# GpSimd's tensor-scalar operations with two steps instead of one, and new instruction orders, in a vision-tower kernel on eight cores

## The chip, the cores and the metric

The kernel runs on the eight cores of one Trainium2 chip, four images to a core. Nothing is exchanged between the cores. The metric is the device time in microseconds of the slowest core, over a whole execution; a profiled execution also has a span, from the first to the last instruction on a core.

## The reference

One transformer layer behind a patch tokenizer, for 32 images of 3 x 336 x 336, so 441 tokens of 256 features an image:

```python
h = tok(x, W, b)                       # 16 x 16 patches, 768 -> 256
z = layernorm(h)
adj = knn_adjacency(z, 32)             # the 32 nearest other tokens of each token
q, k, v = split(z @ Wqkv)              # 8 heads of 64
dots = where(adj, q @ k.T * 64 ** -0.5, -inf)
h = h + (softmax(dots) @ v) @ Wout + bout
z2 = layernorm(h)
fx = z2 @ W_fx + b_fx                  # 8 heads of 64
sw = softmax(((z2 @ W_x + b_x) @ W_slice + b_slice) / clip(temp))   # 64 slices a head
token = (fx.T @ sw) / (sw.sum(tokens) + 1e-5)
token = softmax(q(token) @ k(token).T * 64 ** -0.5) @ v(token)
h = h + (token spread back by sw) @ W_out + b_out
```

## The kernel before

Every f32 factor of a large product is split into a high f16 part and a low one (`x - high`), and a product is three f16 matmuls (high x high, low x high, high x low; lines 610 to 612 hold the helper). So each tensor that goes into a product is copied to f16 by ScalarE (`high_...`) and the rest is subtracted out by VectorE or GpSimd (`low_...`).

The attention of an image is done in 14 steps; a step is two tiles of 128 query rows by 441 keys. For a step (i, s), image i: TensorE forms `scores`; VectorE's `row_minima` (line 1916) scales and masks them into `probs` and finds each row's extreme; ScalarE's `exps` (line 1375) takes exponentials and row sums; VectorE's `recips` (line 1924) takes the reciprocals `rec`; GpSimd's `scale_probs` (line 2560) multiplies both tiles by them; ScalarE's `high_parts` (line 1385) makes the f16 copy in `parts`; GpSimd's `low_parts` (line 2569) subtracts it; SyncE's `turn` (lines 430 and 433) has a DMA transpose `parts` into `probsT`; TensorE's `pv` multiplies with the values. `probs` and `parts` have two buffers each, by the step's number: `row_minima` of step s waits for `low_parts` of step s - 2, and `high_parts` of step s for the transfer of step s - 2. The normalised tokens, `z_parts`, and the slice weights, `sw_hl`, are turned by DMA in the same way (`turn_z1`, `turn_z2`, `turn_sw`), so SyncE's queue carries all loads, turnings and stores.

Around the attention GpSimd also does `low_patches` (the low part of the patches that SyncE's `load` brings), the statistics of the layer norms (`root1`, `root2`: variance plus epsilon into `rstd`, a power, two small products into `nb`), `z1_low` and `z2_low`, `bias_h` and `bias_h2`, and the slice weights (`slice_weights` with `lrec`, `low_sw`). VectorE also does the neighbour search (`neighbours`), the token sums (`tok`), and much of the second half.

Each engine has one program of such calls, written out one by one in an order that a search found; an engine waits on semaphores at its next call and passes nothing by. Work of up to three images is interleaved this way: while the attention of image i runs, the tokenizer and neighbour search of image i + 1 and the second half of image i - 1 go in between. Two lists, `FRONT_SLOTS` and `REST_SLOTS`, give the order in which PSUM banks are used.

Of the kernel before, what the change touches and what calls it, by code (L numbers as in the profile page):

```python
# [100 lines left out]
class Ring:  # L101
# [35 lines left out]
    ("x2", 0, 0), ("gram", 0, 0), ("gram", 0, 1), ("k", 0, 0), ("k", 0, 1), ("gram", 0, 2), ("tok", 1, 1),  # L137
# [13 lines left out]
    ("proj", 0, 3), ("logit", 0, 0), ("logit", 0, 1), ("fx", 0, 0), ("fx", 0, 1), ("fx", 0, 2), ("logit", 0, 2),  # L151
    ("logit", 0, 3), ("fx", 0, 3), ("pv", 1, 0), ("token", 0, 0), ("token", 0, 1), ("tokenT", 0, 0), ("tokenQ", 0, 0),
    ("pv", 1, 1), ("s2", 0, 0), ("attnT", 0, 0), ("blend", 0, 0), ("mix", 0, 0), ("mix", 0, 1), ("out", 0, 0),
    ("out", 0, 1), ("out", 0, 2), ("pv", 1, 2), ("pv", 1, 3), ("out", 0, 3), ("proj", 1, 0), ("proj", 1, 1),
    ("proj", 1, 2), ("proj", 1, 3), ("logit", 1, 0), ("logit", 1, 1), ("fx", 1, 0), ("fx", 1, 1), ("fx", 1, 2),
    ("logit", 1, 2), ("logit", 1, 3), ("fx", 1, 3), ("pv", 2, 0), ("token", 1, 0), ("token", 1, 1), ("tokenT", 1, 0),
    ("tokenQ", 1, 0), ("pv", 2, 1), ("s2", 1, 0), ("attnT", 1, 0), ("pv", 2, 2), ("blend", 1, 0), ("mix", 1, 0),
    ("mix", 1, 1), ("out", 1, 0), ("out", 1, 1), ("out", 1, 2), ("out", 1, 3), ("pv", 2, 3), ("proj", 2, 0),
    ("proj", 2, 1), ("proj", 2, 2), ("proj", 2, 3), ("logit", 2, 0), ("logit", 2, 1), ("pv", 3, 0), ("proj", 3, 0),
    ("fx", 2, 0), ("logit", 2, 2), ("logit", 2, 3), ("fx", 2, 1), ("pv", 3, 1), ("proj", 3, 1), ("fx", 2, 2),  # L160
    ("fx", 2, 3), ("token", 2, 0), ("token", 2, 1), ("tokenT", 2, 0), ("tokenQ", 2, 0), ("logit", 3, 0),
    ("logit", 3, 1), ("s2", 2, 0), ("pv", 3, 2), ("pv", 3, 3), ("proj", 3, 2), ("proj", 3, 3), ("fx", 3, 0),
    ("fx", 3, 1), ("attnT", 2, 0), ("blend", 2, 0), ("mix", 2, 0), ("mix", 2, 1), ("logit", 3, 2), ("logit", 3, 3),
# [8 lines left out]
def build(nc, xt, wtok, btok, wqkv, wout, bout, wfx, bfx, wxT, bx, wslice, bslice, temp,  # L172
# [5 lines left out]
    with ctx:  # L178
# [205 lines left out]
        def _(sp):  # L384
# [110 lines left out]
            turn_z1(1, 0)  # L495
            turn(0, 0)
            turn(0, 1)
            load(2, 0)
# [3 lines left out]
            load(2, 1)  # L502
# [3 lines left out]
            load(2, 2)  # L506
# [8 lines left out]
            turn(1, 1)  # L515
            turn(1, 2)
            turn(1, 3)
            load(2, 3)
            turn_z2(0, 0)
            turn(1, 4)  # L520
            load(3, 0)
            turn_z2(0, 1)
            load(3, 1)
            turn_z1(2, 0)
            turn_z1(2, 1)
            turn_sw(0, 0)
            turn(1, 5)
            turn_sw(0, 1)
            turn(1, 6)
            turn(1, 7)  # L530
            turn(1, 8)
            turn(1, 9)
            turn(1, 10)
            turn(1, 11)
            turn_sw(0, 2)
            turn_sw(0, 3)
            turn(1, 12)
            turn(1, 13)
            load(3, 2)
            store(0, 0)  # L540
            turn(2, 0)
            store(0, 1)
            turn(2, 1)
            load(3, 3)
            turn(2, 2)
            turn_z2(1, 0)
            turn(2, 3)
            turn(2, 4)
            turn_z2(1, 1)
            turn_z1(3, 0)  # L550
            turn_z1(3, 1)
            turn(2, 5)
# [3 lines left out]
            turn_sw(1, 0)  # L556
            turn_sw(1, 1)
            turn_sw(1, 2)
            turn(2, 9)
            turn(2, 10)  # L560
# [3 lines left out]
            turn(2, 13)  # L564
            store(1, 0)
            store(1, 1)
            turn(3, 0)
            turn(3, 1)
            turn(3, 2)
            turn_z2(2, 0)  # L570
            turn(3, 3)
# [4 lines left out]
            turn(3, 7)  # L576
            turn_sw(2, 0)
            turn(3, 8)
            turn_sw(2, 1)
            turn_sw(2, 2)  # L580
            turn(3, 9)
# [3 lines left out]
            turn(3, 12)  # L585
            turn_sw(2, 3)
            turn(3, 13)
            turn_z2(3, 1)
            store(2, 0)
            turn_sw(3, 0)  # L590
            store(2, 1)
            turn_sw(3, 1)
            turn_sw(3, 2)
            turn_sw(3, 3)
            store(3, 0)
# [4 lines left out]
        def _(pe):  # L600
# [276 lines left out]
            def fxs(i, t):  # L877
                ffn_in(i, "fx", wfx_h, wfx_l, ones_fx, t)
# [115 lines left out]
            qk(0, "k", 1)  # L994
            gram(0, 2)
            tok(1, 1)
# [4 lines left out]
            tok(1, 2)  # L1001
            scores(0, 0)
            scores(0, 1)
            tok(1, 3)
            qk(0, "q", 2)
            qk(0, "k", 2)
            vals(0, 0)
            vals(0, 1)
            scores(0, 2)
            scores(0, 3)  # L1010
            scores(0, 4)
            vals(0, 2)
            vals(0, 3)
            qk(0, "k", 3)
            scores(0, 5)
            qk(0, "q", 3)
            scores(0, 6)
            norms(1)
# [3 lines left out]
            scores(0, 7)  # L1022
            scores(0, 8)
            qk(1, "q", 0)
            qk(1, "q", 1)
            scores(0, 9)
            pv(0, 0)
            qk(1, "k", 1)
            pv(0, 1)
            scores(0, 10)  # L1030
            scores(0, 11)
            gram(1, 2)
            scores(0, 12)
            gram(1, 3)
            scores(0, 13)
            scores(1, 0)
            qk(1, "q", 2)
            scores(1, 1)
            pv(0, 2)
            qk(1, "q", 3)  # L1040
            scores(1, 2)
            vals(1, 0)
            pv(0, 3)
            scores(1, 3)
            scores(1, 4)
            proj(0, 0)
            proj(0, 1)
            proj(0, 2)
            proj(0, 3)
            tok(2, 0)  # L1050
            scores(1, 5)
            tok(2, 1)
            qk(1, "k", 2)
            scores(1, 6)
            vals(1, 1)
            scores(1, 7)
            tok(2, 2)
            tok(2, 3)
            logits(0, 0)
            vals(1, 2)  # L1060
            scores(1, 8)
            logits(0, 1)
            vals(1, 3)
            qk(1, "k", 3)
            fxs(0, 0)
            fxs(0, 1)
            fxs(0, 2)
            scores(1, 9)
            logits(0, 2)
            norms(2)  # L1070
# [3 lines left out]
            fxs(0, 3)  # L1074
            qk(2, "q", 0)
            pv(1, 0)
            gram(2, 2)
            gram(2, 3)
            tokens(0, 0)
            tokens(0, 1)  # L1080
            qk(2, "q", 1)
            scores(1, 10)
            scores(1, 11)
            token_tr(0)
            qk(2, "k", 0)
            qk(2, "k", 1)
            token_q(0)
            pv(1, 1)
            token_scores(0)
            scores(1, 12)  # L1090
            scores(1, 13)
            qk(2, "k", 2)
            qk(2, "q", 2)
            attn_tr(0)
            qk(2, "k", 3)
            blend(0)
            mixes(0, 0)
            mixes(0, 1)
            qk(2, "q", 3)
            scores(2, 0)  # L1100
            scores(2, 1)
            outputs(0, 0)
            outputs(0, 1)
            outputs(0, 2)
            scores(2, 2)
            scores(2, 3)
            pv(1, 2)
            pv(1, 3)
            outputs(0, 3)
            scores(2, 4)  # L1110
            proj(1, 0)
            proj(1, 1)
            tok(3, 0)
            proj(1, 2)
            proj(1, 3)
            tok(3, 1)
            vals(2, 0)
            scores(2, 5)
            vals(2, 1)
            vals(2, 2)  # L1120
            vals(2, 3)
# [4 lines left out]
            scores(2, 6)  # L1126
            fxs(1, 0)
            fxs(1, 1)
            scores(2, 7)
            scores(2, 8)  # L1130
            norms(3)
            fxs(1, 2)
            logits(1, 2)
            logits(1, 3)
            fxs(1, 3)
            pv(2, 0)
            scores(2, 9)
            gram(3, 0)
            gram(3, 1)
            qk(3, "k", 0)  # L1140
            qk(3, "k", 1)
            tokens(1, 0)
            tokens(1, 1)
            scores(2, 10)
            scores(2, 11)
            token_tr(1)
            gram(3, 2)
            qk(3, "q", 0)
            token_q(1)
            pv(2, 1)  # L1150
            qk(3, "q", 1)
            token_scores(1)
            gram(3, 3)
            scores(2, 12)
            scores(2, 13)
            qk(3, "k", 2)
            scores(3, 0)
            qk(3, "q", 2)
            attn_tr(1)
            pv(2, 2)  # L1160
            blend(1)
# [3 lines left out]
            qk(3, "k", 3)  # L1165
            qk(3, "q", 3)
            outputs(1, 0)
            outputs(1, 1)
            scores(3, 2)
            outputs(1, 2)  # L1170
            outputs(1, 3)
            pv(2, 3)
            scores(3, 3)
            scores(3, 4)
            proj(2, 0)
            proj(2, 1)
            proj(2, 2)
            proj(2, 3)
            vals(3, 0)
            scores(3, 5)  # L1180
            scores(3, 6)
            vals(3, 1)
            vals(3, 2)
            vals(3, 3)
            scores(3, 7)
            logits(2, 0)
            scores(3, 8)
            logits(2, 1)
            pv(3, 0)
            scores(3, 9)  # L1190
            proj(3, 0)
            fxs(2, 0)
            logits(2, 2)
            logits(2, 3)
            scores(3, 10)
            fxs(2, 1)
            pv(3, 1)
            scores(3, 11)
            scores(3, 12)
            proj(3, 1)  # L1200
            fxs(2, 2)
            fxs(2, 3)
            tokens(2, 0)
            tokens(2, 1)
# [1667 lines left out]
```

## Time and profile before

| | us |
|---|---|
| median of three runs | 505.44 (504.67 to 508.64) |
| the profiled execution's own time | 503.91 |
| its span, slowest core | 501.9 |
| spans of the eight cores | 498.3 to 501.9 |

In the rows below the engines are PE (TensorE's matmuls), PEld (its weight loads), DVE (VectorE), ACT (ScalarE), POOL (GpSimd) and SP (SyncE; SPq its queue of DMA issues). A letter L with a number is a line of the kernel. A busy time is the sum over an engine's instructions without waits, register and semaphore work; an arrow behind an idle time names what ended it. Times of a timeline or a chain are counted from the start of the span.

### The profile page before, as it was taken

Reading aid. Unit: us, or ns where it says so; the run is one execution under the profiler, and the core shown is the slowest. Engines: PE = TensorE matmul, PEld = TensorE weight load, DVE = VectorE, ACT = ScalarE, POOL = GpSimd, SP = SyncE. Lnnn points to the kernel's source line nnn. Section 1 sums busy time; section 2 is a strip of 40 time slices with the busy share of each in tenths; the row PEclk is TensorE's granted clock in tenths of the full one; section 3 lists DMA queues with packets and bytes.
Section 4 is the critical chain, followed back from the end, with each engine's and each line's share of the span. In section 5 each row is a group of like instructions: output and inputs, shape, how many; then the busy total and the mean of one; then the engine's idle time right before and its main releaser. Section 6 shows DMA issues by size and latency. Waiting matters only on the chain.

```text
span 501.9 us, 8900 instructions; the slowest of 8 cores (498.3 to 501.9 us)
## 1 busy us (share of the span) xinstructions
PE 365.2 (73%) x2888; PEld 216.9 (43%) x2888; DVE 297.5 (59%) x829; ACT 265.9 (53%) x573; POOL 403.9 (80%) x422
## 2 busy tenths in 40 slices
PE   4857946756567697777779786698597685597875
PEld 1634722222235463443437543345363443274644
DVE  1439974467665456778575754779476563453532
ACT  3154656555565657466457565466346754624221
POOL 4345999988898999989989999998899999945400
PEclk9789996978878989999999999989978889788969
DMA  5495016635343562743356415553345364441141
GB/s 154 100 276 182 2 21 138 130 80 137 74 75 73 116 133 42 116 104 88 63 139 107 99 39 96 111 99 79 85 107 96 59 106 105 98 83 22 41 71 36
DMA packets 153261, 47.44 MB, mean 95 GB/s; under 512 B 139676, under 2 KB 151680, under 8 KB 153216
## 3 DMA queue, kind: packets, MB, share of 16 engines
q1 hardware_dynamic: 153216, 46.88, 43.7%
q8 instruction: 23, 0.38, 0.3%
q14 instruction: 22, 0.18, 0.1%
HBM read 12.03 MB, written 1.81 MB: 28 GB/s over the span
## 4 chain that ended last, share of the span: by engine, by line
POOL 58%; PE 14%; issue 12%; DVE 7%; DMA 4%; ACT 3%; SPq 1%; DVEq 0%; ACTq 0%; POOLq 0%
POOL probs L2560 23%; POOL parts L2569 16%; POOL patches_l L2511 3%; DVE probs L1916 3%; POOL z_parts L2576 2%; POOL rstd L2520 2%; POOL sw L2597 2%; PE rest L610 2%; POOL sw_hl L2604 2%; PE rest L611 2%; PE rest L612 2%; POOL nb L2523 2%; PE rest L960 1%; DMA patches<-xt 1%; DMA identb_s<-identb 1%
## 5 line engine op out<-in xcount | busy, mean ns | idle before, releaser
L2560 POOL TENSOR_SCALAR probs<-probs,rec 128x441 f32<-128x441 f32 x112 | 154.5, 1395 | 18.7 <-DVE rec L1924 18.6
L2569 POOL TENSOR_TENSOR parts<-probs,parts 128x441 f16<-128x441 f32 x112 | 112.4, 1034 | 1.0
L1385 ACT ACTIVATE parts<-probs 128x441 f16<-128x441 f32 x112 | 63.2, 574 | 75.0 <-POOL probs L2560 72.8
L1916 DVE CUSTOM_DVE_ANT_0 probs<-scores,mask 128x441 f32<-128x441 f32 x112 | 64.5, 615 | 54.4 <-POOL parts L2569 51.7
L1375 ACT ACTIVATE probs<-probs,nmx 128x441 f32<-128x441 f32 x112 | 73.0, 654 | 38.0 <-DVE nmx L1916 37.7
L2511 POOL TENSOR_TENSOR patches_l<-patches,patches_h 128x768 f16<-128x768 f32 x16 | 26.4, 1658 | 25.9 <-ACT patches_h L1287 25.9
L610 PE MATMUL front<-wtok_h,patches_h 128*128 128x256 f16 x96 | 29.2, 304 | 13.5 <-POOL patches_l L2511 9.7
L770 PE MATMUL scores<-k_h,q_h 64*128 64x441 f16 x48 | 18.2, 379 | 28.0 <-DVE nmx L1916 23.0
L1885 DVE MATCH_REPLACE8 score<-top,score 128x441 f32<-128x441 f32 x64 | 38.1, 603 | 0.0
L1883 DVE MAX8 top<-score 128x8 f32<-128x441 f32 x64 | 36.1, 606 | 0.1
L610 PE MATMUL front<-zT,wqkv_h 128*128 128x441 f16 x64 | 23.7, 370 | 13.2 <-DVE q_l L1795 6.2
L611 PE MATMUL front<-wtok_l,patches_h 128*128 128x256 f16 x96 | 29.1, 303 | 0.0
L612 PE MATMUL front<-wtok_h,patches_l 128*128 128x256 f16 x96 | 29.0, 302 | 0.0
L611 PE MATMUL front<-zT,wqkv_h 128*128 128x441 f16 x64 | 23.6, 368 | 0.0
L612 PE MATMUL front<-zT,wqkv_l 128*128 128x441 f16 x64 | 23.5, 367 | 0.0
L1287 ACT ACTIVATE patches_h<-patches 128x768 f16<-128x768 f32 x16 | 13.2, 834 | 18.5 <-DMA patches<-xt 11.8
L770 PEld LDWEIGHTS scores<-k_h,q_h 64*128 64x128 f16 x48 | 4.5, 94 | 42.1 <-issue 41.3
L610 PE MATMUL rest<-wout_h,oT_h 128*128 128x256 f16 x64 | 19.8, 310 | 2.5 <-DVE oT_l L1795 2.5
L1375 ACT ACTIVATION_READ_ACCUMULATOR probs<-probs,nmx 128x1 f32 x112 | 21.0, 187 | 0.0
L611 PE MATMUL rest<-wout_l,oT_h 128*128 128x256 f16 x64 | 19.8, 309 | 0.0
L1795 DVE TENSOR_TENSOR v_l<-front,v_h 128x512 f16<-128x512 f32 (+1 forms) x16 | 9.7, 620 | 17.0 <-ACT v_h L1368 17.0
L612 PE MATMUL rest<-wout_h,oT_l 128*128 128x256 f16 x64 | 19.7, 308 | 0.0
(288 smaller groups left out, 1138.7 us busy)
## 6 DMA issues: line engine op xcount, KB each, us to landing
patches<-xt SPq DMA_DIRECT2D x12, 384.0 KB, 4.8
patches<-xt SPq DMA_DIRECT2D x8, 192.0 KB, 3.7
out<-h SPq DMA_DIRECT2D x3, 384.0 KB
probsT<-wqkv SPq DMA_DIRECT2D x1, 1024.0 KB, 9.4
probsT<-parts SPq DMA_TRANSPOSE x62, 3.5
probsT<-wqkv SPq DMA_DIRECT2D x1, 512.0 KB, 9.6
probsT<-wfx SPq DMA_DIRECT2D x1, 512.0 KB, 6.2
probsT<-wxT SPq DMA_DIRECT2D x1, 512.0 KB, 7.4
```

Source lines behind the costliest of these rows:

```text
L610: mm(out_, lhs[0], rhs[0], start=first, stop=False)
L611: mm(out_, lhs[0], rhs[1], start=False, stop=False)
L612: return mm(out_, lhs[1], rhs[0], start=False, stop=last)
L770: x = mm(X[:, 0:TOKENS], q_[lo, p, cols_of(t)], k_[lo, p, 0:TOKENS], start=first, stop=final)
L1375: A_(probs[probs_place(i, s)][:, j, :], probs[probs_place(i, s)][:, j, :], ACT.Exp, scale=-1.0, bias=nmx[:, n:n + 1], accum_out=den[:, n:n ...
L1385: A_(parts[s % 2][:, 0, j * NP:j * NP + TOKENS], probs[probs_place(i, s)][:, j, :], ACT.Copy).then_inc(part_high, 1)
L1883: V.max(out=top8[:, n, :], in_=tile).then_inc(knn_step, 1)
L1885: V.match_replace(out=tile, in_to_replace=top8[:, n, :], in_values=tile, imm_value=TAKEN)\
L1916: V.tensor_tensor_reduce(out=probs[probs_place(i, s)][:, j, :], in0=score_banks[2 * (s % 2) + j][:, 0:TOKENS], in1=mask[i % 2][:, t, 0:TOK ...
L2511: G_.tensor_tensor(patches_l[t % 2][:], patches[t % 2][:], patches_h[t % 2][:], ALU.subtract)\
L2560: G_.tensor_scalar(probs[probs_place(i, s)][:, j, :], probs[probs_place(i, s)][:, j, :], rec[:, n:n + 1], None, ALU.mult)\
L2569: G_.tensor_tensor(parts[s % 2][:, 1, own], probs[probs_place(i, s)][:, j, :], parts[s % 2][:, 0, own], ALU.subtract)\
```

## The change

GpSimd's one-step `tensor_scalar` operations get a second step that leaves the value as it is: the scaling of the probabilities (128 x 441, f32, in place) and that of `lrec` are followed by times 1.0, and the addition of epsilon is preceded by times 1.0. All other instructions are the same ones. The order of the calls is another one on every engine (SyncE, TensorE, ScalarE, VectorE and GpSimd), and the two slot lists with them. The core of it, with the places in the orders that are spoken of below:

```diff
                 pool.wait_ge(var_ready, 2 * i + g + 1)
-                G_.tensor_scalar(rstd[:, two], mv[:, two, 1], EPS, None, ALU.add).then_inc(rstd_ready, 1)
+                G_.tensor_scalar(rstd[:, two], mv[:, two, 1], 1.0, EPS, ALU.mult, ALU.add).then_inc(rstd_ready, 1)
...
                     n = 2 * probs_place(i, s) + j
-                    G_.tensor_scalar(probs[probs_place(i, s)][:, j, :], probs[probs_place(i, s)][:, j, :], rec[:, n:n + 1], None, ALU.mult)\
-                      .then_inc(scaled, 1)
+                    G_.tensor_scalar(probs[probs_place(i, s)][:, j, :], probs[probs_place(i, s)][:, j, :], rec[:, n:n + 1], 1.0,
+                                     ALU.mult, ALU.mult).then_inc(scaled, 1)
...
-                G_.tensor_scalar(lrec[:, t, 0:n], lrec[:, t, 0:n], RAISED, None, ALU.mult).then_inc(lrec_raised, 1)
+                G_.tensor_scalar(lrec[:, t, 0:n], lrec[:, t, 0:n], RAISED, 1.0, ALU.mult, ALU.mult).then_inc(lrec_raised, 1)
```

SyncE's order, from its first turning on:

```diff
             load(1, 3)
             turn_z1(1, 0)
+            load(2, 0)
+            load(2, 1)
             turn(0, 0)
             turn(0, 1)
-            load(2, 0)
             turn_z1(1, 1)
             turn(0, 2)
             turn(0, 3)
-            load(2, 1)
...
-            load(2, 2)
...
             turn(1, 1)
+            load(2, 2)
```

ScalarE's and VectorE's, in the head:

```diff
             setup_qkv(0)
-            setup_qkv(1)
+            high_patches(1, 1)
             norms(0)
             high_k(0, 0)
+            high_patches(1, 2)
             high_k(0, 1)
-            high_patches(1, 1)
-            high_patches(1, 2)
+            setup_qkv(1)
+            high_patches(1, 3)
...
             setup_logits()
+            neighbours(0, 1, 1)
             tok(1, 2)
+            tok(1, 3)
             row_minima(0, 0)
-            neighbours(0, 1, 1)
+            tok_moments(1, 1)
+            neighbours(0, 1, 2)
             row_minima(0, 1)
```

GpSimd's, in the head and at the first patches of image 2:

```diff
+            root1(0, 0)
             low_patches(1, 0)
-            root1(0, 0)
             root1(0, 1)
             squares(0)
+            bias_h(0)
             low_patches(1, 1)
-            bias_h(0)
+            low_patches(1, 2)
             setup_temp()
+            low_patches(1, 3)
...
             low_parts(0, 5)
-            low_patches(2, 0)
...
             low_parts(0, 11)
+            low_patches(2, 0)
             scale_probs(0, 12)
```

## Rows read from the trace of the kernel before

**Rows 1.** The page's first part: busy time, share of the span, instructions.

```profile
PE 365.2 (73%) x2888; PEld 216.9 (43%) x2888; DVE 297.5 (59%) x829; ACT 265.9 (53%) x573; POOL 403.9 (80%) x422
```

**Rows 2.** The page's chain that ended last, shares of the span by engine.

```profile
POOL 58%; PE 14%; issue 12%; DVE 7%; DMA 4%; ACT 3%; SPq 1%; DVEq 0%; ACTq 0%; POOLq 0%
```

**Rows 3.** Table by stretches: length, each engine's busy time (instructions), clock, DMA.

```profile
0.00:67.50 67.50, 48.02 (x282) 30.82 (x282) 39.71 (x95) 29.68 (x47) 38.89 (x65) 0.92 0.49 133
67.50:160.00 92.50, 56.90 (x373) 26.35 (x374) 53.78 (x163) 54.12 (x123) 84.76 (x74) 0.82 0.46 99
160.00:252.00 92.00, 71.14 (x540) 41.25 (x541) 61.76 (x176) 53.99 (x123) 85.14 (x88) 0.98 0.45 92
252.00:346.00 94.00, 75.41 (x602) 43.60 (x595) 62.72 (x178) 56.36 (x127) 87.24 (x90) 0.96 0.49 97
346.00:442.70 96.70, 69.43 (x633) 42.35 (x632) 55.91 (x166) 55.38 (x126) 91.96 (x90) 0.86 0.48 95
442.70:501.90 59.20, 44.34 (x470) 32.50 (x470) 23.59 (x59) 16.32 (x31) 15.90 (x19) 0.88 0.21 44
```

**Rows 4.** GpSimd's groups: count, busy us, mean ns, idle before.

```profile
L2560 POOL TENSOR_SCALAR probs<-probs,rec 128x441 f32<-128x441 f32 x112 | 154.5, 1395 | 18.7 <-DVE rec L1924 18.6
L2569 POOL TENSOR_TENSOR parts<-probs,parts 128x441 f16<-128x441 f32 x112 | 112.4, 1034 | 1.0
...
L2523 POOL TENSOR_SCALAR nb<-mv,rstd 128x1 f32<-128x1 f32 x32 | 8.0, 265 | 1.6
...
L2595 POOL TENSOR_SCALAR lrec<-lrec 128x8 f32<-128x8 f32 x12 | 2.9, 245 | 5.6 <-DVE lrec L1975 5.6
...
L2595 POOL TENSOR_SCALAR lrec<-lrec 128x4 f32<-128x4 f32 x4 | 0.9, 228 | 0.9 <-DVE lrec L1975 0.9
...
L2478 POOL COPY swT<-bx_s 128x512 f32<-128x512 f32 x1 | 0.6, 617 | 0.0
...
L2470 POOL MEMSET attn<- 128x512 f32 x1 | 0.6, 576 | 0.0
...
L2479 POOL TENSOR_SCALAR temp_s<-temp_s 128x8 f32<-128x8 f32 x1 | 0.3, 268 | 0.1
...
L2465 POOL MEMSET lrec<- 128x32 f32 x1 | 0.1, 124 | 0.0
```

**Rows 5.** GpSimd in order of time: start, us, instruction, count, idle before.

```profile
111.91 5.49 POOL L2560 TENSOR_SCALAR probs<-probs,rec 128x441 f32<-128x441 f32 x4 [1.51 <-DVE rec L1924]
117.37 3.98 POOL L2569 TENSOR_TENSOR parts<-probs,parts 128x441 f16<-128x441 f32 x4
122.86 5.49 POOL L2560 TENSOR_SCALAR probs<-probs,rec 128x441 f32<-128x441 f32 x4 [1.51 <-DVE rec L1924]
```

**Rows 6.** VectorE in order of time, the same pair of steps.

```profile
119.55 0.62 DVE L1916 CUSTOM_DVE_ANT_0 probs<-scores,mask 128x441 f32<-128x441 f32 x1 [3.26 <-POOL parts L2569]
...
121.52 0.62 DVE L1916 CUSTOM_DVE_ANT_0 probs<-scores,mask 128x441 f32<-128x441 f32 x1 [0.27 <-POOL parts L2569]
...
122.60 0.16 DVE L1924 RECIPROCAL rec<-den 128x2 f32<-128x2 f32 x1
```

**Rows 7.** Who waited for whom: us in total, times, longest us.

```profile
ACT parts L1385 <- POOL probs L2560: 72.8, 84, 3.2
...
POOL patches_l L2511 <- ACT patches_h L1287: 25.9, 6, 9.5
```

**Rows 8.** TensorE in order of time, two matmuls of 441 columns.

```profile
200.29 0.35 PE L610 MATMUL front<-zT 128*128 128x441 f16 x1 [1.05 <-issue]
...
200.48 0.35 PE L611 MATMUL front<-zT 128*128 128x441 f16 x1
```

**Rows 9.** The page's DMA issues: count, KB each, median us to landing.

```profile
patches<-xt SPq DMA_DIRECT2D x12, 384.0 KB, 4.8
...
probsT<-parts SPq DMA_TRANSPOSE x62, 3.5
```

**Rows 10.** ScalarE in order of time, one line.

```profile
117.72 1.03 ACT L1385 ACTIVATE parts<-probs 128x441 f16<-128x441 f32 x2 [2.01 <-DMA probsT<-parts]
```

More of the change, by code:

```diff
@@ L538, in _ @@
             turn(1, 13)
+            turn(2, 0)
+            store(0, 0)
             load(3, 2)
-            store(0, 0)
-            turn(2, 0)
             store(0, 1)
@@ L594, in _ @@
             turn_sw(3, 3)
+            store(2, 0)
+            store(2, 1)
             store(3, 0)
@@ L994, in _ @@
             qk(0, "k", 1)
+            tok(1, 1)
             gram(0, 2)
-            tok(1, 1)
             gram(0, 3)
@@ L1592, in _ @@
-            high_patches(3, 1)
-            high_out(1, 0)
-            high_parts(1, 7)
+            high_parts(1, 5)
+            fxs(0, 0)
+            z(2, 0)
+            high_k(1, 3)
+            z1_high(2, 0)
+            z(2, 1)
+            z1_high(2, 1)
+            fxs(0, 1)
+            high_v(1, 2)
+            logit_exp(0, 0)
+            logit_exp(0, 1)
+            high_v(1, 3)
+            fxs(0, 2)
+            exps(1, 6)
+            high_sw(0, 0)
+            high_sw(0, 1)
+            exps(1, 7)
@@ L2171, in _ @@
             proj_moments(0, 1)
+            tok(2, 0)
+            tok(2, 1)
             row_minima(1, 4)
             row_minima(1, 5)
+            tok_moments(2, 0)
+            low_k(1, 2)
             recips(1, 4)
-            tok(2, 0)
-            tok(2, 1)
-            low_k(1, 2)
-            tok_moments(2, 0)
-            low_v(1, 1)
-            row_minima(1, 6)
             recips(1, 5)
@@ L2248, in _ @@
             recips(2, 0)
+            neighbours(2, 1, 4)
             outputs(0, 1)
+            neighbours(2, 1, 5)
             outputs(0, 2)
-            neighbours(2, 1, 5)
+            outputs(0, 3)
             recips(2, 1)
@@ L2296, in _ @@
             logit_sums(1, 2)
             logit_sums(1, 3)
+            low_v(2, 3)
+            low_fx(1, 2)
+            row_minima(2, 7)
+            row_minima(2, 8)
+            low_k(3, 0)
             recips(2, 7)
-            row_minima(2, 8)
+            low_fx(1, 3)
+            gram(3, 0)
             recips(2, 8)
-            gram(3, 0)
             gram(3, 1)
-            low_fx(1, 3)
+            neighbours(3, 0, 0)
+            neighbours(3, 0, 1)
+            gram(3, 2)
+            row_minima(2, 9)
@@ L2304, in _ @@
             low_out(2, 0)
-            neighbours(3, 0, 0)
-            low_k(3, 0)
-            row_minima(2, 9)
             low_k(3, 1)
+            neighbours(3, 0, 2)
+            gram(3, 3)
+            row_minima(2, 10)
+            recips(2, 9)
             tokens(1)
-            recips(2, 9)
-            row_minima(2, 10)
-            neighbours(3, 0, 1)
-            neighbours(3, 0, 2)
+            neighbours(3, 0, 3)
+            recips(2, 10)
+            neighbours(3, 0, 4)
             row_minima(2, 11)
-            recips(2, 10)
@@ L2316, in _ @@
-            recips(2, 11)
-            gram(3, 2)
-            neighbours(3, 0, 3)
             low_q(3, 0)
             low_q(3, 1)
+            neighbours(3, 0, 5)
+            recips(2, 11)
+            row_minima(2, 12)
+            neighbours(3, 0, 6)
+            low_out(2, 1)
             token_shift(1)
-            low_out(2, 1)
-            gram(3, 3)
-            row_minima(2, 12)
             token_attn(1)
-            recips(2, 12)
+            low_q(3, 2)
             row_minima(2, 13)
@@ L2328, in _ @@
             low_k(3, 2)
-            neighbours(3, 0, 4)
-            neighbours(3, 0, 5)
+            recips(2, 12)
+            neighbours(3, 0, 7)
             recips(2, 13)
-            neighbours(3, 0, 6)
+            neighbours(3, 1, 0)
+            neighbours(3, 1, 1)
             low_out(2, 2)
-            neighbours(3, 0, 7)
-            neighbours(3, 1, 0)
-            low_q(3, 2)
+            row_minima(3, 0)
             low_mix(1, 0)
             low_mix(1, 1)
-            row_minima(3, 0)
@@ L2353, in _ @@
+            recips(3, 2)
+            outputs(1, 3)
             row_minima(3, 3)
-            recips(3, 2)
-            neighbours(3, 1, 3)
             proj(2, 0)
             proj(2, 1)
+            recips(3, 3)
             proj_moments(2, 0)
-            row_minima(3, 4)
-            recips(3, 3)
-            proj(2, 2)
             neighbours(3, 1, 4)
             neighbours(3, 1, 5)
+            row_minima(3, 4)
+            proj(2, 2)
             proj(2, 3)
+            proj_moments(2, 1)
@@ L2658, in _ @@
             low_parts(0, 13)
-            low_patches(2, 1)
             scale_probs(1, 0)
@@ L2663, in _ @@
             low_parts(1, 1)
+            low_patches(2, 1)
             scale_probs(1, 2)
@@ L2688, in _ @@
             low_sw(0, 1)
+            scale_probs(1, 6)
             scale_probs(1, 7)
-            scale_probs(1, 8)
             slice_weights(0, 2)
             slice_weights(0, 3)
+            low_parts(1, 6)
+            low_parts(1, 7)
             low_sw(0, 2)
             low_sw(0, 3)
-            low_patches(3, 0)
-            low_parts(1, 7)
+            bias_h(1)
+            scale_probs(1, 8)
+            scale_probs(1, 9)
             low_parts(1, 8)
-            scale_probs(1, 9)
             low_parts(1, 9)
@@ L2703, in _ @@
             low_parts(1, 11)
-            bias_h(1)
             bias_h2(0)
+            bias_h(2)
             scale_probs(1, 12)
-            low_patches(3, 1)
-            low_parts(1, 12)
-            scale_probs(1, 13)
-            low_parts(1, 13)
-            scale_probs(2, 0)
-            scale_probs(2, 1)
-            low_parts(2, 0)
-            low_parts(2, 1)
+            scale_probs(1, 13)
+            low_parts(1, 12)
+            low_parts(1, 13)
+            low_patches(3, 0)
+            scale_probs(2, 0)
+            low_parts(2, 0)
+            scale_probs(2, 1)
+            low_parts(2, 1)
+            low_patches(3, 1)
             scale_probs(2, 2)
```

785 lines of the change are left out of this document (379 added, 406 removed), and 14 rows, old and new, of the table FRONT_SLOTS.

## The prediction

> **What bounds the kernel now.** I read the page's first part, then its chain, then a table by stretches cut at the first scaling of the attention probabilities, between the images and at the last one, then the groups of GpSimd's instructions, and last one pair of attention steps in order of time. GpSimd is the busiest engine, 403.9 us of a span of 501.9 [rows 1], and the chain that ended last lies on it for 58% of the span [rows 2]. The stretches say where. From 67.5 to 442.7 us GpSimd works 84.8 + 85.1 + 87.2 + 92.0 = 349.1 of 375.2 us, so it idles 26.1; in the 67.5 us ahead and the 59.2 us behind there is no scaling at all [rows 3]. In the middle, then, what GpSimd has to do is the time, and outside it the scalings do not matter. The scaling is its costliest group, 112 instructions of 1395 ns, 154.5 us; the subtraction behind it has 112 of 1034 ns [rows 4].
>
> **The price of a two-step scaling.** This is the open number: the trace has no two-step operation of 441 elements. A one-step scaling reads one tensor and costs more than the subtraction, which reads two [rows 4], so reading and writing cannot be its limit. Its price per element is steep at any width: 228 ns for 4 elements and 245 for 8 is 4 ns each; from 8 to 441 it is (1395 - 245) / 433 = 2.66 ns each [rows 4]. The two-step forms that exist are flat: 265 ns for 1 element, 268 for 8 [rows 4]. These two differ in where their scalar comes from, so this is a hint and no proof, but it points to a dearer start (268 against 245) and a much cheaper element. What an element costs GpSimd when it only streams is seen in rows without a scalar operation: a memset goes from 124 ns at 32 elements to 576 at 512, 0.94 ns each, and a copy of 512 takes 617, 1.2 each with its start [rows 4]. My price is the two-step start plus the memset's rate, 268 + 433 x 0.94 = 675 ns. From below I bound it by the copy cut to width, 617 x 441 / 512 = 531; from above, inside this case, by the copy's whole rate, 268 + 433 x 1.2 = 788. Beyond stand the subtraction's 1034, no change at 1395 + 23 (the dearer start), and a second pass over the data, 1395 + 433 x 2.66 = 2547. I take 675 because the streaming rows are the nearest in kind: one input, f32, no second tensor.
>
> The row shows 1395 ns for a body of one operation [rows 4]. The Trainium skill (GPSIMD Engine Reference, section 3.1, Elementwise — side-by-side cycle accounting) says of bodies with at most two operations an element that the port bounds them, at 1.03 cycles an element. By that rule a second multiplication changes nothing, which speaks against this change. At the 1.2 GHz of the page's section 1 it gives an estimate of 0.38 us for 441 elements in either form, 0.64 with the start of the rows; if the two-step form alone obeyed it, the sum below would end at 434. The one-step row does not agree with the rule.
>
> **The sum.** 112 scalings save 1.395 - 0.675 = 0.72 us each, 80.6 us of GpSimd's time. With the price's ends it is 96.8 or 68.0. Started one behind the other, four scalings take 117.37 - 111.91 = 5.46 us, 1.365 each [rows 5], so the reported duration may stand for the spacing.
>
> Does the path get all of it? Look at a pair of steps of image 0. Four scalings begin at 111.91, four subtractions at 117.37, the next four scalings at 122.86: a period of 10.95 [rows 5]. GpSimd idles 1.51 in it, waiting for a reciprocal. VectorE in turn waited for the first step's subtractions until 119.55 and for the second's until 121.52, and the first step's reciprocal, at 122.60, stands behind both in its queue [rows 6]. So the period is eight GpSimd operations and a fixed answer of 1.51. The scalings lie inside it, and 4 x 0.72 off gives 8.1. ScalarE's f16 copies, one behind each scaling, waited 72.8 us for scalings in all [rows 7], so they have room.
>
> In the later three stretches GpSimd's idle time is 18.4 of 282.7 us, since other work fills the gaps [rows 3]. There the other engines come closer. Scalings are 29.9 + 37.7 + 39.4 = 107 us of GpSimd's time there (80 counted, a few of them cut at the borders), so 107 x 0.72 / 1.395 = 55 go. VectorE's share rises from 62.7 / 94 to 62.7 / 74.5, 84%, in the third stretch. TensorE's 75.4 there would be over the whole stretch [rows 3], but that is no bound: matmuls of 441 columns start 0.19 us apart and are reported as 0.35 [rows 8], so reported time overlaps itself. With queues in a fixed order and three engines near 85%, I expect more waiting for one another. If GpSimd kept its 93% nothing is given back; if it fell to the 80% of its whole-span share [rows 1], 209.4 / 0.80 - (282.7 - 54.9) = 34 us would be. I take the middle, 86.5%, hence 14 us given back.
>
> The small operations: `rstd` (16) and `lrec` (16) become two-step as well, by 268 against 245 some 0.03 us dearer each, 1 us in all, partly on the last image's tail.
>
> **The orders.** Which work is done does not change, only when. SyncE now issues `load(2, 0)` and `load(2, 1)` ahead of `turn(0, 0)`. Both wait for subtractions of image 1 that GpSimd does before any scaling, and `turn(0, 0)` itself waits for the first step behind those, so I cost them at nothing; if that cover were gone, the first turns would come later by about one transfer of patches, 4.8 us once [rows 9]. GpSimd has `low_patches(2, 0)` six steps later, and `bias_h(0)` ahead of `low_patches(1, 1)`, into the head's gap where it waited up to 9.5 us for ScalarE's `patches_h` [rows 7]; ScalarE has `high_patches(1, 1)` earlier as well. That could begin the scalings some us sooner, but VectorE has `neighbours(0, 1, 1)` and `tok(1, 3)` ahead of the first `row_minima`, which pulls the other way. Taken as 0, with -5 to +5 in the range. The tail's 59.2 us are dependent work of the last image and stay.
>
> Sum against the profiled execution's own 503.9 us (501.9 and 2.0 around it; the median of the runs is 1.5 higher): 503.9 - 80.6 + 1 + 14 = 438. Ends: with 531 ns and the same give-back 422, with 788 ns and the full 34 us 471.
>
> **Rivals.** (a) *The second step runs at the subtraction's rate.* For it: 1034 ns is the usual price of an elementwise body here; against it, the scaling has one input. 112 x 0.36 = 40 us less, little given back: 467. (b) *The turning DMA takes the wait's place.* `parts` has two buffers; a step's f16 copies may begin only when the transfer of two steps back has landed. Before, ScalarE waits 2.01 us for that at 117.72, ahead of two copies of 1.03 together [rows 10]; a transfer lands 3.5 us after its issue as a median [rows 9]. Transfer, copies and the last subtraction are 3.5 + 1.03 + 1.03 = 5.6, under the new period of 8.1. With the other step's transfer ahead of it, 9.1, it is 1.0 over, and if all 28 pairs met that, 28 us come back: 424 + 28 = 452 without the 14 us above, 466 with them. I put it at 459. (c) *The change does not do what it says*: an element costs 2.66 ns in two steps as in one. Then only starts grow, 112 x 0.023 + 1 = 3.6, and new orders meet old durations: 507. For it: nothing in the rows says that the slow part is the missing second step; against it, the flat two-step rows. The Trainium skill's rule (GPSIMD Engine Reference, section 3.1), that one operation an element and two cost alike, would make it this case. (d) *Slower: each step is a pass of its own.* 433 x 2.66 = 1.15 us more per scaling (2547 ns), 129 us on an engine that is full in just that stretch: 633. It decides as soon as a scaling costs 45 ns more than now (5 us over 112). For it: two-step starts are indeed dearer; against it, the step from 1 to 8 elements, 3 ns in the rows, would be 7 x 5.3 = 37 by it.
>
> **How the numbers follow.** Forecast 0.62, (a) 0.10, (b) 0.10, (c) 0.10, (d) 0.08. The likeliest gives 438. The range of 418 to 472 takes in the price's ends, the head's 5 us, (a) and (b), and leaves out (c) and (d), 0.18. A measurement here tells 1%, about 5 us, from no change. Faster by more: 0.62 + 0.10 + 0.10 = 0.82; within: 0.10; slower: 0.08.
>
> **What would show it.** The scaling's group: 112 at 531 to 788 ns, GpSimd's busy time near 324 us. A pair of image 0 in which nothing else stands between: 8.1 us. First scaling near 67 us, last subtraction near 377, a tail of 59. The give-back: GpSimd's share between these two near 88%, with VectorE or ScalarE ending its waits; if instead ScalarE's f16 copies wait for DMA landings it is (b). I am wrong if the scaling's row stays over 1 us, or if the row is short and the pair's period does not follow it.

## The result, and the profile after

The changed kernel takes 436.08 us (median of four runs, 434.16 to 437.14) against 506.19 of the kernel before beside it: a ratio of 0.861, interval 0.856 to 0.865. Forecast were 438 us, and 418 to 472 as the range. The profiled execution took 437.14 us with a span of 434.6; before, 503.91 and 501.9. Medians here leave out executions in a slower state, in which the cores of one die take longer at a lower granted clock: one of the changed kernel's later ones (449.01 us) and two of the run with both third buffers (430.35 and 434.34).

The page's first part and chain, answering to [rows 1, 2]:

```profile
PE 348.0 (80%) x2888; PEld 212.8 (49%) x2888; DVE 298.5 (69%) x829; ACT 261.6 (60%) x573; POOL 321.0 (74%) x422
...
PE 31%; POOL 24%; DMA 13%; DVE 9%; issue 9%; ACT 8%; SPq 5%; DVEq 0%; ACTq 0%; POOLq 0%
```

GpSimd's busy time fell by 83 us, and the chain no longer lies mostly on GpSimd: its share went from 58% to 24%, TensorE's from 14% to 31%. VectorE's and ScalarE's busy times moved by 1 and 4 us. TensorE's fell by 17 us for the same 2888 matmuls. The table by stretches, cut at the first scaling and behind the last subtraction as in [rows 3] (length, each engine's busy time, clock, DMA), with the whole middle of before in front:

```profile
67.50:442.70 375.20, 272.89 (x2136) 153.55 (x2136) 234.16 (x677) 219.85 (x497) 349.10 (x339) 0.90 0.47 96
```

```profile
0.00:64.23 64.23, 44.66 (x288) 28.74 (x288) 41.74 (x99) 27.22 (x43) 41.58 (x65) 0.97 0.57 152
64.23:371.60 307.37, 257.91 (x2138) 150.65 (x2140) 232.87 (x674) 217.99 (x499) 263.77 (x340) 0.94 0.59 113
371.60:434.60 63.00, 45.41 (x470) 33.37 (x464) 23.94 (x58) 16.40 (x31) 15.66 (x20) 0.86 0.25 49
```

The middle went from 375.2 to 307.4 us, 67.8 less; the head is 3.3 shorter and the tail 3.8 longer, which cancel. In the middle GpSimd works 263.8 us, 85.3 less than the 349.1 of before, and idles 43.6 instead of 26.1. So 85 us came off and 17.5 were given back. The granted clock of the middle was 0.90 before and is 0.94 now (1 stands for the upper of TensorE's two levels, 2.4 GHz, 0.5 for the lower, 1.2), while TensorE's busy share rose from 73% to 84%. Its matmuls were reported as shorter (the 96 of the tokenizer's first product 280 ns for 304), and the forecast had no term for that. GpSimd's groups, answering to [rows 4] (count, busy us, mean ns, idle before):

```profile
L2569 POOL TENSOR_TENSOR parts<-probs,parts 128x441 f16<-128x441 f32 x112 | 112.7, 1037 | 5.9 <-ACT parts L1385 5.0
L2560 POOL TENSOR_SCALAR probs<-probs,rec 128x441 f32<-128x441 f32 x112 | 69.5, 637 | 27.6 <-DVE rec L1924 27.3
...
L2518 POOL TENSOR_SCALAR rstd<-mv 128x2 f32<-128x2 f32 x16 | 3.1, 192 | 15.9 <-DVE mv L1842 14.9
...
L2595 POOL TENSOR_SCALAR lrec<-lrec 128x8 f32<-128x8 f32 x12 | 2.5, 204 | 5.7 <-DVE lrec L1975 5.7
```

A scaling takes 637 ns for 1395. The subtraction behind it did not move (1037 for 1034), and it now heads the list. The small operations are cheaper with two steps than with one (`rstd` 192 for 230, `lrec` 204 for 245), where I had them dearer. One pair of steps of image 0 in GpSimd's order of time, answering to [rows 5]:

```profile
98.71 2.46 POOL L2560 TENSOR_SCALAR probs<-probs,rec 128x441 f32<-128x441 f32 x4 [1.54 <-DVE rec L1924]
101.14 4.00 POOL L2569 TENSOR_TENSOR parts<-probs,parts 128x441 f16<-128x441 f32 x4
106.65 2.49 POOL L2560 TENSOR_SCALAR probs<-probs,rec 128x441 f32<-128x441 f32 x4 [1.51 <-DVE rec L1924]
```

The period is 7.94 us for 10.95, and the idle time in it is the same 1.51 to the hundredth: the scalings' saving passed through in full here, as the loop said. VectorE in the same pair, answering to [rows 6]:

```profile
103.87 0.61 DVE L1916 CUSTOM_DVE_ANT_0 probs<-scores,mask 128x441 f32<-128x441 f32 x1
...
105.31 0.62 DVE L1916 CUSTOM_DVE_ANT_0 probs<-scores,mask 128x441 f32<-128x441 f32 x1 [0.29 <-POOL parts L2569]
...
106.39 0.16 DVE L1924 RECIPROCAL rec<-den 128x2 f32<-128x2 f32 x1
```

The second step's minima still wait for the last subtraction (105.31), and the first step's reciprocal (106.39) stands behind them. The first step's minima (103.87) no longer wait for theirs; they come right behind the neighbour search. The waits (engine and line, what for, us in total, times, longest), two of which answer to [rows 7]:

```profile
POOL probs L2560 <- DVE rec L1924: 27.3, 23, 2.7
...
POOL patches_l L2511 <- ACT patches_h L1287: 16.2, 9, 3.3
...
ACT parts L1385 <- POOL probs L2560: 10.6, 9, 3.2
...
ACT parts L1385 <- DMA probsT<-parts: 7.6, 6, 3.2
...
POOL parts L2569 <- ACT parts L1385: 5.0, 6, 1.4
```

ScalarE waits 10.6 us for scalings, no longer 72.8. GpSimd waits 27.3 us for reciprocals (18.7 idle ahead of the scalings before, [rows 4]), and for the first time 5.0 for f16 copies.

### The profile page after: what moved, and what is told of

It reads as the page before. It is cut to its first block, busy times and chain, and to the rows that moved or that the text cites. A ratio compares the mean times of both kernels' runs of the same rounds, so it can differ in the third digit from the quotient of the medians.

```text
span 434.6 us, 8902 instructions; the slowest of 8 cores (423.4 to 434.6 us)
## 1 busy us (share of the span) xinstructions
PE 348.0 (80%) x2888; PEld 212.8 (49%) x2888; DVE 298.5 (69%) x829; ACT 261.6 (60%) x573; POOL 321.0 (74%) x422
## 4 chain that ended last, share of the span: by engine, by line
PE 31%; POOL 24%; DMA 13%; DVE 9%; issue 9%; ACT 8%; SPq 5%; DVEq 0%; ACTq 0%; POOLq 0%
POOL parts L2569 9%; DMA probsT<-parts 6%; POOL probs L2560 4%; DMA patches<-xt 4%; PE front L610 3%; PE rest L610 3%; PE front L611 3%; PE front L612 3%; PE rest L611 3%; PE rest L612 3%; SPq L412 2%; ACT probs L1375 2%; PE scores L770 2%; PE rest L960 2%; DVE probs L1916 2%
## 5 line engine op out<-in xcount | busy, mean ns | idle before, releaser
L2569 POOL TENSOR_TENSOR parts<-probs,parts 128x441 f16<-128x441 f32 x112 | 112.7, 1037 | 5.9 <-ACT parts L1385 5.0
L2560 POOL TENSOR_SCALAR probs<-probs,rec 128x441 f32<-128x441 f32 x112 | 69.5, 637 | 27.6 <-DVE rec L1924 27.3
L1385 ACT ACTIVATE parts<-probs 128x441 f16<-128x441 f32 x112 | 58.7, 567 | 18.9 <-POOL probs L2560 10.6
L2511 POOL TENSOR_TENSOR patches_l<-patches,patches_h 128x768 f16<-128x768 f32 x16 | 28.3, 1770 | 16.2 <-ACT patches_h L1287 16.2
L610 PE MATMUL front<-wtok_h,patches_h 128*128 128x256 f16 x96 | 26.9, 280 | 7.8 <-POOL patches_l L2511 3.4
L611 PE MATMUL front<-wtok_l,patches_h 128*128 128x256 f16 x96 | 26.9, 280 | 0.0
L612 PE MATMUL front<-wtok_h,patches_l 128*128 128x256 f16 x96 | 26.8, 279 | 0.0
L610 PE MATMUL front<-wqkv_h,zT 128*128 128x256 f16 x48 | 14.2, 295 | 12.4 <-DVE q_l L1795 7.8
L770 PE MATMUL scores<-k_h,q_h 64*128 64x441 f16 x48 | 17.5, 365 | 6.6 <-DVE nmx L1916 5.1
L1924 DVE RECIPROCAL rec<-den 128x2 f32<-128x2 f32 x56 | 8.7, 158 | 16.3 <-ACT probs L1375 16.0
L611 PE MATMUL rest<-wout_l,oT_h 128*128 128x256 f16 x64 | 18.9, 296 | 0.0
```

Of the source, the lines that this page charges most:

```text
L610: mm(out_, lhs[0], rhs[0], start=first, stop=False)
L611: mm(out_, lhs[0], rhs[1], start=False, stop=False)
L612: return mm(out_, lhs[1], rhs[0], start=False, stop=last)
L770: x = mm(X[:, 0:TOKENS], q_[lo, p, cols_of(t)], k_[lo, p, 0:TOKENS], start=first, stop=final)
L1385: A_(parts[s % 2][:, 0, j * NP:j * NP + TOKENS], probs[probs_place(i, s)][:, j, :], ACT.Copy).then_inc(part_high, 1)
L2511: G_.tensor_tensor(patches_l[t % 2][:], patches[t % 2][:], patches_h[t % 2][:], ALU.subtract)\
```

## The experiments

Twelve runs follow, one of them the changed kernel again. Ratios are to the kernel before on the same chip.

**The two halves of the change, each alone.** The first takes the old orders with the two-step forms, the second the new orders with the one-step forms:

```diff
 # before.py, all three operations, no call moved
-G_.tensor_scalar(..., rec[:, n:n + 1], None, ALU.mult)
+G_.tensor_scalar(..., rec[:, n:n + 1], 1.0, ALU.mult, ALU.mult)
```

> The old orders with all three two-step forms. Theory (the price alone does it): GpSimd's scalings fall from 154 to about 70 us, and the time falls by that less 10 to 20 us given back, to 431 to 446 us, within 10 us of the changed kernel's 436. Rival (the new orders carry a good part of the 70 us, since the old ones were laid out for scalings of 1.4 us): 452 us or more.

> The new orders with the one-step forms. Theory (price alone): the scalings are at 1395 ns again and the time is that of before within 2%, 497 to 516 us. Rival (the new orders themselves gain): under 495 us. A third way, that orders laid out for short scalings are bad for long ones: over 516 us.

The old orders with two steps took 436.70 us, ratio 0.862 (0.858 to 0.866). That is the changed kernel's time; the two intervals lie on one another. The middle stretch of this run (columns as above), and the group of its scalings:

```profile
67.77:373.90 306.13, 252.18 (x2136) 146.28 (x2136) 234.07 (x676) 217.28 (x496) 263.91 (x339) 0.97 0.58 117
```

```profile
L2560 POOL TENSOR_SCALAR probs<-probs,rec 128x441 f32<-128x441 f32 x112 | 69.5, 637 | 25.5 <-DVE rec L1924 24.8
```

It gives back as much as the changed kernel does (306.1 - 263.9 = 42.2 us idle for 43.6). The new orders with one step took 503.17 us, ratio 0.994 (0.991 to 0.996), with scalings of

```profile
L2560 POOL TENSOR_SCALAR probs<-probs,rec 128x441 f32<-128x441 f32 x112 | 154.6, 1399 | 17.2 <-DVE rec L1924 16.9
```

So the two-step forms are the whole gain (the last run below shows that the small operations have no part in it), and the new search is worth 0.6% at the old prices and nothing that shows at the new ones. The rival that the orders carry a good part falls.

**What the price hangs on.** The changed kernel with trial operations behind GpSimd's last one (one execution, 431.65 us):

```diff
             low_sw(3, 3)
+            flat_x, flat_y = [x[:, :, :].rearrange("p k n -> p (k n)") for x in patches]
+            one_s = half_s[:, 0:1]
+            G_.tensor_scalar(flat_x[:, 0:8], flat_x[:, 0:8], one_s, None, ALU.mult).then_inc(tried, 1)
+            pool.wait_ge(tried, 1)
+            G_.tensor_scalar(flat_x[:, 0:8], flat_x[:, 0:8], one_s, 1.0, ALU.mult, ALU.mult).then_inc(tried, 1)
...
```

> The changed kernel with a row of trial operations behind GpSimd's last one, while it would idle, on tiles of patches that nothing reads any more: one-step and two-step forms at 8, 110, 220 and 441 elements, and other pairs of operations at 441. Theory: the price hangs on there being a second step, whichever it is; one-step rises by 2.66 ns an element and two-step by 0.8 to 0.95, for a scalar from memory and for a constant alike. Rivals: it hangs on the pointer (constant and one step is cheap too), or on mult followed by mult (mult and add at 441 over 1 us).

GpSimd in order of time there (start, us). One step and two steps alternate at 8, 110, 220 and 441 elements; then at 441: a constant in one step (2834), two constants (2836), times and plus (2838), plus in one step (2840), plus and times (2842), min and max of constants (2844), two scalars from memory (2846), a copy, and a product of two tensors:

```profile
400.58 0.32 POOL L2818 TENSOR_SCALAR patches<-patches,half_s 128x8 f32<-128x8 f32 x1
401.00 0.27 POOL L2820 TENSOR_SCALAR patches<-patches,half_s 128x8 f32<-128x8 f32 x1
401.37 0.58 POOL L2822 TENSOR_SCALAR patches<-patches,half_s 128x110 f32<-128x110 f32 x1
402.04 0.37 POOL L2824 TENSOR_SCALAR patches<-patches,half_s 128x110 f32<-128x110 f32 x1
402.51 0.84 POOL L2826 TENSOR_SCALAR patches<-patches,half_s 128x220 f32<-128x220 f32 x1
403.44 0.45 POOL L2828 TENSOR_SCALAR patches<-patches,half_s 128x220 f32<-128x220 f32 x1
403.99 1.40 POOL L2830 TENSOR_SCALAR patches<-patches,half_s 128x441 f32<-128x441 f32 x1
405.48 0.64 POOL L2832 TENSOR_SCALAR patches<-patches,half_s 128x441 f32<-128x441 f32 x1
406.21 1.32 POOL L2834 TENSOR_SCALAR patches<-patches 128x441 f32<-128x441 f32 x1
407.62 0.56 POOL L2836 TENSOR_SCALAR patches<-patches 128x441 f32<-128x441 f32 x1
408.28 0.65 POOL L2838 TENSOR_SCALAR patches<-patches,half_s 128x441 f32<-128x441 f32 x1
409.02 1.42 POOL L2840 TENSOR_SCALAR patches<-patches,half_s 128x441 f32<-128x441 f32 x1
410.54 0.65 POOL L2842 TENSOR_SCALAR patches<-patches,half_s 128x441 f32<-128x441 f32 x1
411.27 0.56 POOL L2844 TENSOR_SCALAR patches<-patches 128x441 f32<-128x441 f32 x1
411.94 0.71 POOL L2846 TENSOR_SCALAR patches<-patches,half_s 128x441 f32<-128x441 f32 x1
412.71 0.55 POOL L2848 COPY patches<-patches 128x441 f32<-128x441 f32 x1
413.34 1.12 POOL L2850 TENSOR_TENSOR patches<-patches 128x441 f32<-128x441 f32 x1
```

Every one-step form is at 1.32 to 1.42 us and every two-step form at 0.56 to 0.71, whichever the operations. All eight cores show the same seventeen durations to 0.01 us. Nor does the company of other engines matter: in the busy middle the 112 scalings took 1385 to 1429 ns each before and 628 to 652 after. One-step rises by (1.40 - 0.58) / 331 = 2.5 ns an element, two-step by (0.64 - 0.37) / 331 = 0.82; with two constants it takes as long as a copy (0.56 and 0.55). A scalar from memory costs 0.08 us more than a constant, with either form. The number of steps is the cause; both rivals fall. What the engine does differently for one step is not shown by any run. The two-step slope agrees with what the Trainium skill says of bodies with up to two operations (GPSIMD Engine Reference, section 3.1: 1.03 cycles, by estimate 0.86 ns at the page's 1.2 GHz); the one-step slope does not, at three times that.

**How far the gain follows the price.** In the next kernel one of a step's two tiles is scaled in one step; in the one after, the second tile is scaled over 8 columns only:

```diff
+steps = (None, ALU.mult) if j == 0 else (1.0, ALU.mult, ALU.mult)
```

> New orders; of the two tiles of a step the first is scaled in one step, the second in two: 56 x 0.76 = 43 us of GpSimd's time come back. If GpSimd is still the bound, the time is 436 + 43 = 479 or so. If the 17 us more of GpSimd's idle time in the changed kernel are slack that work can move into, 462 to 470 us.

```diff
+own = slice(0, TOKENS if j == 0 else 8)
```

> The changed kernel in which the second tile of each step is scaled over its first 8 columns only; the rest of that scaling is left out. GpSimd has 56 x 0.37 = 21 us less to do. If GpSimd is still the bound it falls by about 20, to 416; if the bound has moved for good, by under 6, to 430 or more; on the line of the two halves of the price so far (42 and 25 us for 42 us each), by about 8 to 12, to 424 to 428.

The first took 461.42 us (ratio 0.912, 0.907 to 0.917), the second 433.42 (0.854, 0.849 to 0.859). The changed kernel, run again beside the second, took 434.19 (0.857, 0.852 to 0.861).

> The changed kernel itself, beside the three that follow: 436 us.

The middle stretch and the group of scalings of the first, then the middle stretch and two waits of the second:

```profile
65.30:398.30 333.00, 267.08 (x2160) 153.96 (x2162) 231.73 (x674) 222.63 (x500) 306.52 (x340) 0.92 0.53 104
```

```profile
L2561 POOL TENSOR_SCALAR probs<-probs,rec 128x441 f32<-128x441 f32 x112 | 112.2, 1017 | 16.8 <-DVE rec L1924 16.8
```

```profile
64.76:366.48 301.72, 252.48 (x2130) 147.98 (x2130) 230.78 (x672) 215.97 (x499) 242.10 (x338) 0.95 0.59 116
```

```profile
POOL probs L2561 <- DVE rec L1924: 31.7, 33, 2.7
...
POOL parts L2570 <- ACT parts L1385: 14.1, 17, 2.8
```

On the new orders, then: 42 us of scalings off (154.6 to 112.2) brought 42 us (503.2 to 461.4). Another 43 off (to 69.5) brought 25 to 27. Another 18 off (the group of the second tile's 8 columns still takes 15.3 us) brought 1, within the noise. GpSimd's idle time in the middle is 26.5, 43.6, 59.6 us along these three. Somewhere between a mean of 1.0 us a scaling and 0.62, what is saved begins to turn into GpSimd waiting, for reciprocals above all, and in the last run for f16 copies (14.1 us for 5.0). Of the three outcomes named for that run it is the second, that the bound has moved for good; a line through the two halves, 424 to 428, is not what happened.

**The loop through two buffers.** A third buffer of probabilities where memory is free, for image 0 and then for the late steps too:

```diff
 def probs_place(i, s):
-    return (i * STEPS + s) % PROBS
+    return s % 3 if i == 0 else (i * STEPS + s) % PROBS
...
+        probs.append(h2[:, :, :].rearrange("p t e -> p (t e)")[:, 0:2 * TOKENS].rearrange("p (j n) -> p j n", j=2))
```

> The changed kernel with a third buffer of probabilities for image 0 alone, in memory that is unused then. Theory (the loop through two buffers, with its fixed answer of 1.5 us a pair, sets image 0's stretch): a step's minima no longer wait for the subtractions of two steps back, the pair period goes from 7.9 to 6.6 to 7.2 us, GpSimd's waits for reciprocals in that stretch (9.3 us in all) mostly go, and the time falls by 5 to 9 us, to 427 to 431. Rival (the turning DMA or the other engines hold image 0 as well, or the images behind it wait for something else): within 3 us of 436.

> As the run before, and a third buffer as well from step 9 of image 2 on, where the tokenizer's weights are no longer needed. Theory: the same wait also costs GpSimd some 10 us there, so 3 to 7 us more fall, to 421 to 427. Rival (in the later images other work fills the gaps or other engines are late): no further change, within 3 us of the run before.

They took 431.28 us (0.851, 0.848 to 0.854) and 428.96 (0.845, 0.842 to 0.849) beside the changed kernel's 434.19. The third buffer for image 0 brings 2.9 us, less than the 5 to 9 of the theory; the late steps 2.3 more, again less. The intervals of neighbours overlap, so the size of each part is uncertain; the 5.2 us of both together are clear of the noise. The pairs of image 0 in the first of them:

```profile
90.19 2.46 POOL L2570 TENSOR_SCALAR probs<-probs,rec 128x441 f32<-128x441 f32 x4 [0.98 <-DVE rec L1934]
...
97.93 1.24 POOL L2570 TENSOR_SCALAR h<-h,rec 128x441 f32<-128x441 f32 x2 [1.30 <-DVE rec L1934]
...
105.50 1.25 POOL L2570 TENSOR_SCALAR probs<-probs,rec 128x441 f32<-128x441 f32 x2 [1.15 <-DVE rec L1934]
```

The period is 7.7 and 7.6, not 6.6 to 7.2. VectorE in the same place, working up to the minima that lead to the last of these:

```profile
102.50 0.08 DVE L1895 MATCH_VALUE_LOAD score<-top,score 128x8 f32 x1
102.57 0.60 DVE L1895 MATCH_REPLACE8 score<-top,score 128x441 f32<-128x441 f32 x1
103.08 0.61 DVE L1926 CUSTOM_DVE_ANT_0 probs<-scores,mask 128x441 f32<-128x441 f32 x1
```

They begin without a wait, right behind the neighbour search of image 1, which the order puts ahead of them. So in this pair the wait on the buffers went, and the place in the queue took over. An order made for three buffers was not tried.

**Is another engine the bound now?** Three kernels with less work on one engine each: the neighbour search over 176 of 441 keys, the second tile's f16 copy over 8 columns, and the scores without their third product. In the second, GpSimd also zeroes both `parts` buffers whole at the start:

```diff
-tile = score[:, 2 * g + n, 0:TOKENS]
+tile = score[:, 2 * g + n, 0:176]
```

> The changed kernel with the neighbour search over the first 176 of 441 keys only; the search among the others is left out. VectorE has some 40 us of 298 less to do. If VectorE's queue now sets the time (in image 0 it works without a pause from 98 to 113 us), it falls by 15 us or more, to 420 or less; if it is late only in places, by 4 to 10, to 425 to 431; if it does not matter, under 4.

```diff
+n = TOKENS if j == 0 else 8
+A_(parts[s % 2][:, 0, j * NP:j * NP + n], probs[probs_place(i, s)][:, j, 0:n], ACT.Copy).then_inc(part_high, 1)
```

> The changed kernel in which ScalarE's f16 copy of the second tile of each step takes its first 8 columns only; the rest of that copy is left out. ScalarE has about 20 us of 262 less to do, all of it between a scaling and a subtraction. Were ScalarE the bound, 10 us or more would fall; I expect under 5 (431 or more), as its longest waits are for VectorE's minima.

```diff
-products = [(q_h, k_h), (q_h, k_l), (q_l, k_h)]
+products = [(q_h, k_h), (q_h, k_l)]
```

> The changed kernel without the third product (q low by k high) in the attention scores; that product is left out. TensorE has 56 steps x 2 x 0.19 = 21 us of dense time less to do. Were TensorE the bound in the middle, 10 us or more would fall, to 426 or less; if no engine alone sets the time any more, by 2 to 7; nothing if it has slack throughout.

Busy times in the three, in that order, each from its page's first part:

```profile
PE 347.8 (81%) x2888; PEld 212.5 (49%) x2888; DVE 266.3 (62%) x829; ACT 261.6 (61%) x573; POOL 320.2 (74%) x422
```

```profile
PE 342.8 (80%) x2888; PEld 210.4 (49%) x2888; DVE 297.0 (69%) x829; ACT 243.1 (57%) x573; POOL 322.8 (75%) x422
```

```profile
PE 342.2 (79%) x2760; PEld 208.9 (48%) x2760; DVE 298.3 (69%) x829; ACT 262.2 (61%) x573; POOL 321.0 (74%) x422
```

The run nearest to the changed kernel on the same chip is the one of the next paragraph, 435.49 us. VectorE did 32 us less and the time was 434.92 us (0.861, 0.856 to 0.866): nothing. ScalarE did 18 less: 431.26 (0.856, 0.851 to 0.860), some 4 us shorter, but with overlapping intervals. TensorE had 128 matmuls less: 433.12 (0.859, 0.854 to 0.864), also within the intervals.

This last run is a weaker test than it was meant to be. The matmuls of a step's two tiles start together: two products of the changed kernel at 55.08 us, the next two at 55.27. So what left TensorE is about 56 x 0.19 = 11 us and not 21, and its busy time fell by 6.

None of the three engines, relieved by itself, gives a gain clear of the noise, and GpSimd gave none either. The transfers and the queue of their issues (13% and 5% of the chain) were relieved in no run.

**The small operations back to one step.**

> The changed kernel with one step in the 32 small operations (rstd, lrec), two in the scalings. By the rows a small one costs 40 ns more in one step, 1.3 us in all, most of it beside other work: the time stays within 2 us of the changed kernel's 435 to 436 (ratio to before 0.855 to 0.865). Rival (they stand on the chain between the stages, so each is paid in full and its followers come late): 3 us or more longer.

435.49 us, ratio 0.862 (0.856 to 0.867): no difference from the changed kernel's 0.861 and 0.857. Their rows in that run (the mean of `rstd` holds one operation of 1081 ns; the median is 230):

```profile
L2518 POOL TENSOR_SCALAR rstd<-mv 128x2 f32<-128x2 f32 x16 | 4.5, 282 | 14.1 <-DVE mv L1842 13.1
L2595 POOL TENSOR_SCALAR lrec<-lrec 128x8 f32<-128x8 f32 x12 | 2.9, 241 | 5.8 <-DVE lrec L1975 5.8
```

## Why the prediction was right, and where it was not

- **The bound.** Right: GpSimd in the middle set the time. The chain left it for the most part when it was relieved, and the first 42 us came off one for one.
- **The price.** 675 ns were forecast, 637 measured, inside 531 to 788. That the second step is what makes an element cheap is shown by the trial operations, at 2.5 and 0.82 ns an element. The hint from the rows was sound; the memset's rate of 0.94 was a little high. It makes 4 us: 85.0 us saved, not 80.6.
- **The loop.** Right: 7.94 us a pair for 8.1, with the same 1.51 idle.
- **The give-back.** 17.5 us for 14; GpSimd's share of the middle is 263.8 / 307.4 = 85.8%, where I wrote near 88%. I had put all of it into the later three images and none into image 0. Cut at each image's first scaling (before: 67.5, 145.4, 251.8 and 354.9 us, so the stretches of [rows 3] run over these borders), GpSimd's idle time in us is:

  | image | before | changed kernel | old orders, two steps |
  |---|---|---|---|
  | 0 | 6.1 | 9.7 | 9.7 |
  | 1 | 8.5 | 9.2 | 13.9 |
  | 2 | 8.6 | 18.1 | 14.7 |
  | 3 | 2.9 | 6.6 | 4.0 |

  The later three give back 13.9 us, as forecast; the 3.6 of image 0 are the term that the sum left out. In image 2 GpSimd waits 9.1 us for reciprocals (6.0 before), 3.7 for f16 copies (none before) and 3.2 for VectorE's layer-norm statistics (0.2 before). The reason that I gave, engines near 85% getting in one another's way, is not borne out for VectorE: its share is highest in image 1, 79%, where only 0.7 us were given back, and taking 32 us from it freed nothing that can be measured. For TensorE and ScalarE it is open. What moved the time beyond the noise is a dependence: both third buffers together brought 5.2 us. Why the rest is lost is not shown.
- **The small operations.** Wrong in sign: forecast 1 us dearer, they became 1.1 us cheaper in all (`rstd` 3.7 to 3.1 us, `lrec` 2.9 to 2.5 and 0.9 to 0.8). I had read a dearer two-step start from `temp_s` and `nb`; at 8 elements the trial took 0.27 us in two steps and 0.32 in one. It is far inside the noise.
- **The orders.** Taken as 0, and 0 in the run with old orders. Head (-3.3) and tail (+3.8) cancelled. I had said that the tail stays at 59.2; the new orders lengthen it (62.8 us with one-step forms), the old orders with two steps hardly do (60.5).
- **The rivals.** (a) falls with 637 ns, (c) and (d) with the same row. (b) is there in small: ScalarE waits 7.6 us for landings in six places (2.0 in one before), and GpSimd 5.0 for copies, not 28. What it costs in time was not tried with a third buffer of `parts`.

That the sum, 438 us, came within 1 us of the profiled execution from whose like it was counted, and within 2 us of the median, is partly luck: the scalings saved 4 us more than forecast and 3.5 us more were given back. Both are small next to 80.

## What to carry to other kernels

On GpSimd, try giving a single f32 tensor-scalar operation of some hundred elements a second step that leaves the value as it is. A hint is a row with one input that costs more than a row with two. When the fullest engine is relieved, expect the gain one for one only until its idle time begins to grow: here half of the saving came in full, the next half at 60%, and the rest not at all. The old order, found at the old prices, served as well here as the new one, so keeping it is worth trying before another search.

The best kernel of these runs is the one with the third buffers early and late, 428.96 us beside 434.19 of the changed one and 507.07 of the one before.

## What was not expected of the hardware

- GpSimd's one-step tensor-scalar operation, with a constant or a scalar from memory, multiplication or addition alike, took 1.32 to 1.42 us for 441 f32 elements, more than a product of two tensors (1.12) and over twice the two-step form.
- The one-step addition to `rstd` (2 elements) has a mean of 230 ns before and of 282 with the small operations back in one step, but the same median, 228 and 230 ns (191 with two steps). The second mean holds one operation of 1081 ns among sixteen, at 49 us. In the runs with the new orders that one operation is near 1.1 us on some cores, in one step and in two; on others the subtraction of a weight just ahead of it takes 3.1 us for 2.1. Why was not found.
- The granted clock of the middle rose from 0.90 to 0.94 when GpSimd was relieved, and TensorE's busy time fell by 17 us with it.
- The matmuls of a step's two tiles, which use 64 rows each, start at the same time (55.08 us both) and not one behind the other.
